# Rotary products read from PSUM, score halves by even and odd windows, and a state-space scan with its decay in PSUM

### Which function is being tuned?

```python
def ssm(u, A_log, W_x, W_dt, b_dt, D_param):
    x_dbl = einsum('bld,ed->ble', u, W_x)
    dt_raw, B_sel, C_sel = split(x_dbl, [64, 80])
    dt = softplus(einsum('blr,dr->bld', dt_raw, W_dt) + b_dt)
    A_bar = exp(dt[..., None] * -exp(A_log))            # 16 states
    dB_u = (dt * u)[..., None] * B_sel[:, :, None, :]
    h[t] = A_bar[t] * h[t - 1] + dB_u[t]                # the scan
    return einsum('bldn,bln->bld', h, C_sel) + u * D_param

for i in range(6):
    # attention: 16 heads of 64, windows of 32, each with the window before it
    q, k, v = split(shift_tokens(x) @ Wqkv[i])
    q, k = l2norm(q) * q_scale[i], l2norm(k) * k_scale[i]
    q = q * cos * scale + rotate_half(q) * sin * scale
    k = k * cos / scale + rotate_half(k) * sin / scale
    sim = where(mask, -big, 8 * q @ k.T)
    x = softmax(sim) @ v @ Wo[i] + x
    # feed-forward
    xn = layernorm(shift_tokens(x)) * g + b
    a, gate = split(xn @ W1 + b1)
    x = (a * gelu(gate)) @ W2 + b2 + x
```

### What was edited?

State-space loop: the whole `dbu` is made by GpSimd from a whole `b_rep`; ScalarE writes the decay to two PSUM banks; the scan is two scans of 512 columns that read it there; the product with C of the state before stands between them.

```diff
-        for n in range(N_ST):
+        def b_keep(n):
             act.wait_ge(S["a_b_mm"], n + 1)
             need(act, S["a_dbu"], n - 1)
-            nc.scalar.activation(halves(b_rep[:, n % 2, BY_DVE:]), ... [:, :, 0:BY_POOL],
-                                 ACT.Copy).then_inc(S["a_b"], 1)
-            need(act, S["a_scan"], n - 1)
-            nc.scalar.activation(a_bar[:, n % 2, :], dt[:, :], ACT.Exp, scale=a_neg[:, n:n + 1])
+            nc.scalar.activation(b_rep[:, n % 2, :], k.banks[:, 4 * BANK:6 * BANK], ACT.Copy).then_inc(S["a_b"], 1)
+        b_keep(0)
+        for n in range(N_ST):
+            if n + 1 < N_ST:
+                b_keep(n + 1)
+            for c in range(NCH):
+                need(act, S["a_scan"], NCH * (n - 1) + c + 1)
+                nc.scalar.activation(bank[c][:, :], dt[:, c * BANK:(c + 1) * BANK], ACT.Exp, scale=a_neg[:, n:n + 1])
...
-            nc.vector.tensor_tensor(dbu[:, n % 2, 0:BY_DVE], dtu[:, 0:BY_DVE], bank[0][:, 0:BY_DVE], ALU.mult)
-            nc.vector.tensor_tensor_scan(h[:, n % 2, :], a_bar[:, n % 2, :], dbu[:, n % 2, :], 0.0, ...)
+            nc.vector.tensor_tensor_scan(h[:, n % 2, at], bank[c][:, :], dbu[:, n % 2, at], start, ...)
+        for n in range(N_ST):
+            scan(n, 0)
+            if n >= 1:
+                by_c(n - 1)
+            scan(n, 1)
...
-            nc.gpsimd.tensor_tensor(dbu[:, n % 2, BY_DVE:], dtu[:, BY_DVE:], b_rep[:, n % 2, BY_DVE:], ALU.mult)
+            nc.gpsimd.tensor_tensor(dbu[:, n % 2, :], dtu[:, :], b_rep[:, n % 2, :], ALU.mult)
```

```diff
-        act_copy(qk_raw[:, u, j * BANK:(j + 1) * BANK], bank[j % 2][:, :])
-    def act_square ... qk_raw;   def pool_square ... qk_raw
+    def square(act, g, n, u, j):
+        nc.scalar.activation(qk_sq[:, j * BANK:(j + 1) * BANK], bank[j % 2][:, :], ACT.Square)
...
-        nc.vector.tensor_scalar(sums, sums, 1e-24, None, ALU.max)
+        nc.scalar.activation(norm_floor[:, :], norm_sq[:, :], ACT.Relu, bias=k.eps[:, 2:3])
...
-    def cos(dve, ...):  nc.vector.tensor_tensor(qk_rot 128x1024, qk_raw, table)
-    def sin(eng, ...):  eng.tensor_tensor(rot_b 128x512, qk_raw, table)          # on GpSimd
+    def cross(dve, g, n, u, j):
+        done(dve, g, "squared%d" % j)
+        raw = by_half(bank[j % 2][:, :])
+        nc.vector.tensor_tensor(by_half(qk_rot[:, u, part]), raw, table(0), ALU.mult)
+        nc.vector.tensor_tensor(by_half(rot_b[:, part]), raw[:, :, ::-1, :], table(2 * DH), ALU.mult)
...
-        nc.vector.tensor_tensor(both, both, rot_b[...], ALU.add)                 # rope
+        nc.gpsimd.tensor_tensor(both, both, rot_b[...], ALU.add)
-        nc.vector.tensor_tensor(heads, heads, rnorm[...].broadcast, ALU.mult)    # unit
+        nc.gpsimd.tensor_tensor(heads, heads, rnorm[:, u, ...].broadcast, ALU.mult)
```

```diff
-            ins = nc.tensor.transpose(..., x_twice[:, w, ...], ident)            # 4 windows
+            ins = nc.tensor.transpose(..., x_a[:, first:first + BLK], ident)     # 2
...
+    def mask_in(act, g, n, u, wb):
+        done(act, g - 1, "shifted1")  or  done(act, g, "shifted0")
+        nc.scalar.activation(scores[:, :], k.mask[:, first, :], ACT.Copy)
     def score(pe, g, n, u, wb):
-        nc.tensor.matmul(bank[4 + wb][:, :], k.ident_bf[:, :], k.mask[:, first, :], start=True, stop=True)
...
-            for hpl in range(2):
-                ins = nc.tensor.matmul(out_bank(u, hpl)[:, w2 * 256:(w2 + 1) * 256], x_keys[...], prob_t[... 64 columns])
+            ins = nc.tensor.matmul(out_bank(u, w2)[:, :], x_keys[64 * w2:64 * w2 + 64, g % 3, wb, :], prob_t[...])
```

```diff
-        nc.tensor.matmul(bank[1][:, 0:1], f_sq[:, :], k.mean[:, 0:1], ...)
+        nc.tensor.matmul(ffn[:, late], k.mean[:, :], f_sq[:, :], ...)
-        f_spread: nc.tensor.matmul(bank[1][:, BLK:2 * BLK], f_rstd.broadcast, ident)
...
-        "vector": [(unit, 3, 1), (shift, 4, 0), (f_norm, 6), (y_keep, 5, dve_copy, 0, 0), (shift, 4, 1),
-                   (f_hidden, 6), (norm2, 2, 1), (f_out, 6), (norm2, 2, 0), (sums, 4), (rope, 2, 0), (rope, 2, 1),
-                   (cos, 1, 0), (cos, 1, 1), (residual, 5), (unit, 2, 0)],
-        "gpsimd": [(sin, 2, 0), (sin, 2, 1), (sin, 2, 3), (rotary_next, 1), (probs, 4), (pool_square, 1, 0),
-                   (pool_square, 1, 1), (sin, 1, 2), (tail, 3)],
-    DEEPEST = 6
+        "tensor": [(attend, 4, 0), (heads_turn, 2, 0), (f_up, 5, "f_gates"), (heads_turn, 2, 1), (attend, 4, 1),
+                   (f_up, 5, "f_values"), (vo, 1), (score, 3, 1), (out, 4, 0), (f_down, 5), (out, 4, 1), (project, 0, 0),
+                   (project, 0, 1), (out, 4, 2), (heads_turn, 2, 2), (out, 4, 3), (heads_turn, 2, 3), (keys_turn, 1),
+                   (project, 0, 2), (f_centre, 4), (prob_turn, 3, 0), (project, 0, 3), (prob_turn, 3, 1), (f_var, 4),
+                   (score, 2, 0)],
+        "scalar": [(prob_keep, 4, act_copy, 1), (f_std, 5), (tables, 5, "gelu_and_others"), (y_keep, 4, act_copy, 0, 1),
+                   (f_gelu, 5), (q_keep, 2, act_copy, 0, 1), (mask_in, 3, 1), (y_keep, 4, act_copy, 1, 1),
+                   (y_keep, 4, act_copy, 1, 0), (tables, 5, "natural_log_exp_and_others"), (q_keep, 2, act_copy, 1, 0),
+                   (vo_keep, 1), (exps, 3), (mask_in, 2, 0), (q_keep, 2, act_copy, 0, 0), (square, 0, 0),
+                   (q_keep, 2, act_copy, 1, 1), (square, 0, 1), (k_keep, 2, act_copy, 2), (norms, 1),
+                   (k_keep, 2, act_copy, 3), (square, 0, 2), (f_square, 4), (keys_keep, 1, act_copy),
+                   (prob_keep, 3, act_copy, 0), (square, 0, 3)],
+        "vector": [(f_norm, 5), (y_keep, 4, dve_copy, 0, 0), (shift, 3, 0), (norm2, 1, 1), (f_hidden, 5), (shift, 3, 1),
+                   (f_out, 5), (sums, 3), (cross, 0, 0), (cross, 0, 1), (residual, 4), (norm2, 0, 0), (cross, 0, 2),
+                   (cross, 0, 3)],
+        "gpsimd": [(rope, 1, 0), (rotary_next, 2), (unit, 2, 1), (rope, 1, 1), (probs, 3), (tail, 3), (unit, 1, 0)],
+    DEEPEST = 5
```

More of the change, by code:

```diff
@@ L12 @@
 from contextlib import ExitStack
+from itertools import product
 import concourse.bass as bass
@@ L35 @@
 EPS = 1e-5
+TINY = 1e-24
 DEPTH = 6
@@ L278, in b_mm @@
             need(pe, S["a_b"], n)
-            need(pe, S["a_dbu_dve"], n)
-            for to, at, cols in ((0, 0, BY_DVE), (4, BY_DVE, BY_POOL), (5, BY_DVE + BY_POOL, BY_POOL)):
-                ins = nc.tensor.matmul(bank[to][:, 0:cols], pick[:, n, :], bc3[:, at:at + cols], start=True, stop=True)
+            for c in range(NCH):
+                ins = nc.tensor.matmul(bank[4 + c][:, :], pick[:, n, :], bc3[:, c * BANK:(c + 1) * BANK], start=True,
+                                       stop=True)
             ins.then_inc(S["a_b_mm"], 1)
@@ L286, in tensor @@
         for n in range(N_ST):
+            if n + 2 < N_ST:
+                b_mm(n + 2)
             need(pe, S["a_hc"], n)
@@ L358, in vector, with scan, by_c @@
         softplus_dve(dve, ch, DVE_PART).then_inc(S["a_dt"], 1)
[L360 to L373, removed]
+        def scan(n, c):
+            at = slice(c * BANK, (c + 1) * BANK)
+            dve.wait_ge(S["a_abar"], NCH * n + c + 1)
+            if c == 0:
+                dve.wait_ge(S["a_dbu"], n + 1)
+                need(dve, S["a_hc"], n - 1)
+                start = 0.0
+            else:
+                dve.wait_ge(S["a_scan"], NCH * n + c)
+                start = h[:, n % 2, at.start - 1:at.start]
+            nc.vector.tensor_tensor_scan(h[:, n % 2, at], bank[c][:, :], dbu[:, n % 2, at], start, ALU.mult,
                                          ALU.add).then_inc(S["a_scan"], 1)
-            if n + 1 < N_ST:
-                own_dbu(n + 1)
-            dve.wait_ge(S["a_scan"], n + 1)
+        def by_c(n):
+            dve.wait_ge(S["a_scan"], NCH * n + NCH)
             need(dve, S["a_y_mm"], n - 1)
@@ L1048, in norm2 @@
         done(dve, g, "squared%d squared%d" % (2 * side, 2 * side + 1))
-        done(dve, g - 1, "norms")
-        sums = norm_sq[:, side * HEADS:(side + 1) * HEADS]
-        nc.vector.tensor_reduce(sums, qk_sq[:, side * INNER:(side + 1) * INNER].rearrange("p (h d) -> p h d", d=DH),
+        done(dve, g - 1, "norm_floors")
+        nc.vector.tensor_reduce(norm_sq[:, side * HEADS:(side + 1) * HEADS], side_of(qk_sq, side),
                                 AX, ALU.add).then_inc(S["sq_summed%d" % side], 1)
-        done(dve, g, "sq_summed%d" % side)
@@ L1054, in norm2 @@
-        nc.vector.tensor_scalar(sums, sums, 1e-24, None, ALU.max).then_inc(S["norm2_%d" % side], 1)
     def norms(act, g, n, u):
-        done(act, g, "norm2_0 norm2_1")
-        nc.scalar.activation(log_norm2[:, :], norm_sq[:, :], ACT.Ln).then_inc(S["norm_logs"], 1)
+        done(act, g, "sq_summed0 sq_summed1")
+        nc.scalar.activation(norm_floor[:, :], norm_sq[:, :], ACT.Relu, bias=k.eps[:, 2:3]).then_inc(S["norm_floors"], 1)
+        done(act, g, "norm_floors")
+        nc.scalar.activation(log_norm2[:, :], norm_floor[:, :], ACT.Ln, bias=k.eps[:, 3:4]).then_inc(S["norm_logs"], 1)
```

(81 more changed lines are left out.)

183 lines of the change are left out of this document (60 added, 123 removed).

### What does the profiler show before the change?

How to read it: one execution, slowest core, us unless ns; L and a number is a source line. 1 busy time by engine, 2 the same in 40 slices (tenths; PEclk the granted TensorE clock), 3 DMA queues, 4 the chain that set the end, 5 groups by cost and what they waited for, 6 DMA issues and landing times.

```text
span 988.8 us, 17517 instructions; the slowest of 8 cores (981.6 to 988.8 us)
## 1 busy us (share of the span) xinstructions
PE 793.6 (80%) x6163; PEld 582.6 (59%) x6163; DVE 786.3 (80%) x1011; ACT 631.4 (64%) x1228; POOL 580.7 (59%) x334
## 2 busy tenths in 40 slices
PE   5366799956856698889888998899888998888896
PEld 2133466624423476667666776677666666666775
DVE  1888411157869999999999999999999999999942
ACT  5544364535163577777777777678776777667764
POOL 1888011116778767687657677677657667667310
PEclk9588799986987799999999999999999999999997
DMA  8800000000000020002100030002100000000000
GB/s 247 268 2 0 1 0 1 1 0 1 1 0 1 1 92 2 1 2 69 46 1 1 24 91 2 1 2 66 49 2 1 7 19 1 2 2 1 2 2 14
DMA packets 9498, 25.30 MB, mean 26 GB/s; under 512 B 2860, under 2 KB 5452, under 8 KB 8292
## 3 DMA queue, kind: packets, MB, share of 16 engines
q1 hardware_dynamic: 9412, 24.18, 8.1%
HBM read 23.85 MB, written 0.33 MB: 24 GB/s over the span
## 4 chain that ended last, share of the span: by engine, by line
PE 34%; DVE 33%; issue 14%; ACT 12%; POOL 5%; DMA 1%; SPq 1%; DVEq 0%; ACTq 0%; POOLq 0%
DVE qk_rot L1077 10%; DVE qk_rot L1101 8%; PE banks L1023 7%; PE banks L1276 6%; PE banks L472 4%; PE banks L458 3%; PE banks L1348 3%; ACT q_z L964 3%; POOL dbu L397 3%; DVE xn L1338 2%; DVE row_max L1200 2%; ACT qk_raw L964 2%; POOL conv_acc L792 1%; ACT gate L1361 1%; ACT y_t L964 1%
## 5 line engine op out<-in xcount | busy, mean ns | idle before, releaser
L1087 POOL TENSOR_TENSOR rot_b<-qk_raw,rot 128x512 f32<-128x512 f32 x120 | 214.3, 1805 | 0.0
L1223 POOL TENSOR_TENSOR prob<-prob,row_inv 128x1024 f32<-128x1024 f32 x30 | 81.1, 2704 | 213.4 <-DVE row_inv L1218 213.4
L1276 PE MATMUL banks<-y_t,w_vo 128*128 128x128 f32 x960 | 129.1, 279 | 11.4 <-ACT y_t L964 11.1
L1276 PEld LDWEIGHTS banks<-y_t,w_vo 128*128 128x128 f32 x960 | 118.7, 193 | 30.4 <-issue 29.2
L1077 DVE TENSOR_TENSOR qk_rot<-qk_raw,rot 128x1024 f32<-128x1024 f32 x60 | 121.6, 2064 | 4.7 <-ACT qk_raw L964 4.7
L1023 PE MATMUL banks<-w_qk,x_a 128*128 128x512 f32 x240 | 115.6, 607 | 6.3 <-ACT qk_raw L964 3.1
L1043 POOL TENSOR_TENSOR qk_sq<-qk_raw 128x512 f32<-128x512 f32 x60 | 118.0, 1984 | 3.6 <-ACT qk_raw L964 3.3
L1094 DVE TENSOR_TENSOR qk_rot<-qk_rot,rot_b 128x1024 f32<-128x1024 f32 x60 | 117.7, 2004 | 0.0
L964 ACT ACTIVATE qk_raw<-banks 128x512 f32<-128x512 f32 x120 | 71.7, 599 | 41.8 <-PE banks L1023 41.8
L1101 DVE TENSOR_TENSOR qk_rot<-qk_rot,rnorm 128x1024 f32<-128x1024 f32 x60 | 93.9, 1604 | 0.8
L1145 PE MATMUL banks<-ident,qk_rot 128*128 128x128 f32 x480 | 70.5, 281 | 16.7 <-DVE qk_rot L1101 15.3
(11 more groups left out here) (192 smaller groups left out, 1690.0 us busy)
## 6 DMA issues: line engine op xcount, KB each, us to landing
w_qk<-in_w_qk SPq DMA_DIRECT2D x6, 1024.0 KB, 12.3
wv_t<-in_wv_t SPq DMA_DIRECT2D x6, 512.0 KB, 5.0
w_o<-in_w_o SPq DMA_DIRECT2D x6, 512.0 KB, 6.8
w_up<-in_w_up SPq DMA_DIRECT2D x1, 2048.0 KB
w_dn<-in_w_dn SPq DMA_DIRECT2D x1, 2048.0 KB
w<-in_w SPq DMA_DIRECT2D x6, 341.0 KB, 3.5
w<-in_w SPq DMA_DIRECT2D x6, 192.0 KB, 3.4
pick<-in_pick SPq DMA_DIRECT2D x1, 768.0 KB, 7.8
```

The source lines that it names most:

```text
L1087: eng.tensor_tensor(side_of(rot_b, side)[:, :, d0:d0 + DH // 2], side_of(qk_raw[:, u, :], side)[:, :, s0:s0 + DH // 2], table.unsqueeze(1) ...
L1223: eng.tensor_tensor(pr, pr, row_inv[:, u, :].unsqueeze(2).broadcast_to([P, 16, DH]), ALU.mult).then_inc(S["probs"], 1)
L1276: ins = nc.tensor.matmul(out_bank(u, 6)[:, 0:BLK], w_vo[:, layer % 2, HP * h2 + 2 * hpp + hpl, :], y_t[:, i, :], start=(i == 0), stop=(i = ...
```

### What were the times without the change?

| | before |
|---|---|
| device time, median of 3 runs | 996.28 us (992.82 to 1016.39) |
| span of the profiled execution, slowest core | 988.8 us (no device time of its own was kept for it; the median above lies 7.5 us over it) |
| spans of the eight cores | 981.6 to 988.8 us |
| mean granted TensorE clock of the dies | 0.934 and 0.937 |
| TensorE busy (matmul) | 793.6 us, 80% |
| VectorE busy | 786.3 us, 80% |
| ScalarE busy | 631.4 us, 64% |
| GpSimd busy | 580.7 us, 59% |

### What was expected?

The prediction took VectorE to bound the layers, busy 627.6 of 660 us. Rounds 3.4 us shorter over thirty-one rounds, some 105 us, and 5 us off the state-space loop led to 886 us, between 850 and 945.

### What happened to the run time?

New time over old: 0.846, so faster.

The changed kernel takes 841.62 us (median of 4 runs, 836.01 to 844.43), against 994.55 us for the kernel before (median of 4 runs). The ratio is 0.846 with a 95% interval of 0.842 to 0.851: 153 us less. Each ratio rests on a kernel's executions without those in which the cores of one die ran some per cent longer at a lower granted clock, while the medians are over all of them. Measured again beside the experiments, the kernel before took 991.2 and 994.1 us, so a difference of three or four microseconds between two kernels means little.

The account below looks back on a forecast made before the run.

Parts of the forecast that it names:

- VectorE bounded the layers and TensorE would come next: Layers: VectorE, busy 627.6 of 660 us, falls to about 15 us per item; TensorE at some 17.5 becomes longest.
- eight products out of PSUM cost 5.5 us per item: Layers, VectorE: eight added products of 512 columns out of PSUM, at 0.69 us each, cost 5.5 us per item.
- GpSimd's new work is 10.8 us per item: Layers: four new GpSimd operations of 1024 columns at 2.70 us, 10.8 us; GpSimd in all 15 or 16 us.
- rounds would last 18.7 us: Layers: engines at 15 to 17.5 us in fixed orders still wait, so a round takes 18.7 us.
- thirty-one rounds each gain 3.4 us: Layers: each round gets 3.4 us shorter, over thirty-one rounds some 105 us.
- the state-space loop gains 5 us: State-space loop, paced by GpSimd: 5 us off for sixteen states, give or take 10.
- the right alternative: State-space loop: if scans out of PSUM disturb GpSimd less, its 1024 columns take 2.7 us, not 4.5.
- The strongest way to the other side: Layers: GpSimd's four operations at its squares' rate, 16 us, rounds of 23, 1020 us; slower by over 2% had chance 0.05.

### Why the prediction had the direction right and the size wrong

The prediction was 886 us, 850 to 945, and 841.6 came. The main cause of the gain is that VectorE's work shrank and moved off GpSimd's way, and what decides this is the place of one operand. Once VectorE's rotary products read their input from SBUF again, and nothing else of the change was undone, the kernel took 1009.0 us, 167 more than the changed kernel and 1.8% more than the kernel before. The operand alone is not the whole: with it in PSUM, but the sum of the rotary products and the product with the inverse norms back on VectorE, the kernel took 901.0 us.

- **That VectorE bounded the layers and TensorE would come next: right.** VectorE was busy 95% of the time from the first to the last projection before; after, TensorE is at 98%. With the sum and the norm product put back on VectorE alone, VectorE was at 98%.
- **That eight products out of PSUM cost 5.5 us per item: right in size.** They took 0.69 and 0.68 us each. The prediction took this price from the row of an instruction that read PSUM as well, without a reason why it should hold beside a busier GpSimd. From SBUF the same products took 1.31 and 1.57 us in the mean.
- **That GpSimd's new work is 10.8 us per item at the 2.70 us of its old product: wrong, and it hides the mechanism.** The four instructions took 8.5 us (two of 2.37, two of 1.90), and the old, untouched product fell from 2.70 to 1.90 us as well. All of GpSimd's work came to 11.0 us per round, where 15 or 16 were forecast. The 2.70 held a wait: a VectorE instruction with two SBUF operands and a GpSimd instruction hold each other up for a whole instruction. The same wait stood in the 2.00 us of VectorE's sums, which took 1.22 us with GpSimd nearly at rest, and in the 2.06 us of its cosine products, whose 1024 columns took 1.4 us as two products from PSUM. The prediction read these means as the price of the work. The Trainium skill has the rule, on the page "SBUF — State Buffer", section "SBUF: two separate sides": the port pair that VectorE and GpSimd share "is an exclusive lock, not a bandwidth split", for VectorE instructions with two SBUF inputs against GpSimd's that read SBUF. The traces agree: 0.68 us of product took 2.38 beside GpSimd's 1.9.
- **That rounds would last 18.7 us, 17.5 of TensorE's work and 1.2 of waits between four engines in fixed orders: this is the term that failed by size.** The round took 17.1 us: TensorE's work was 16.8 and its waits 0.3. So the waits were 0.9 us too high and the work 0.7. Of the 0.7, 0.4 came from dividing a stretch of 660 us by thirty, when it held more than thirty rounds of 21.5 us (TensorE's work before was 18.2 us per round, not 18.6). The rest is that the work fell by 1.4 us, not by 1. That the waits stayed away because the other three engines had room (VectorE was at 84%, ScalarE at 87, GpSimd at 64) fits the numbers, but no run tests it by itself. A wait can also cost clock, though it does not each time. In the kernel with its products from SBUF TensorE waited 2.4 us for VectorE once per round. Behind one of these waits came 4.2 us at a granted clock of 0.59, and in other rounds the clock stayed at 1.00; over the layers it was 0.92, and 0.99 in the changed kernel.
- **That thirty-one rounds each gain 3.4 us: short by 33 us.** The forecast took 22.1 us for a round before and 18.7 after; they were 21.5 and 17.1. The layers gained 138 us: 128.6 in 29 rounds at 4.4 us each, and 9.3 in the drain, one round shorter, which the sum counted only as a round like the others.
- **That the state-space loop gains 5 us: the stage gained 12.** A state fell from 3.99 to 3.02 us. With the decay put back in SBUF alone it took 4.36 us and the kernel 861.3 us. The prediction had the right alternative (2.7 us for GpSimd's product, if scans out of PSUM disturb it less), but gave it half weight; it was 2.35.
- **The strongest way to the other side, GpSimd's four new operations at the rate of its squares, 16 us together and 1020 us in all, did not happen.** The squares' 1.98 us held a wait too: their shortest took 1.04. The kernel with its products from SBUF came to 1009.0 us, near the 1020, but by another way: GpSimd's four operations took 9.3 us there, and VectorE's eight products 6.0 us more per round. That the two numbers lie near each other is luck.

The gains do not add up part by part. The products from SBUF cost 167 us beside a busy GpSimd and 67 us (967.6 against 901.0) beside one that is nearly at rest. What the mask copies are worth is smaller: with the mask put into the scores bank by a matmul again, and not by ScalarE, the kernel took 857.5 us, 16 more. What the new order of the lists, the new score halves and the feed-forward in one bank brought by themselves was not tried.

### What carries over to other kernels?

Before a mean duration on VectorE or GpSimd is used as a price, look at its shortest and its median, and at what the other engine does beside it: here a mean far over the shortest, without idle time before it, was a wait hidden in the row (2.00 us against 1.16 for VectorE's sum). Where both engines are at work, give VectorE at most one SBUF operand, so leave one input in PSUM where a matmul or ScalarE can put it there. In the changed kernel, which does this, VectorE's rotary products and scans and GpSimd's products beside them all stayed within 0.05 us of their shortest time. And test a claimed limit in both directions: adding TensorE work of 0.43 us per round cost 16 us, its length on the chain and a little more. Taking 0.89 us per round away gave back only 0.4, since a wait for one copy by ScalarE lay just beneath.

### What did the runs show of the hardware?

- VectorE's products of 512 float32 columns took 0.68 us from two SBUF operands and 0.68 to 0.69 with one in PSUM, as long as GpSimd rested; the scans of 512 columns took 1.19 and 1.20 us. The place of the operand costs nothing in itself.
- GpSimd's time for 1024 columns depends on its operands: 2.35 to 2.37 us for two full ones, 1.90 where one is a value broadcast over 64 columns; VectorE took 1.22 and 1.21 us for the same two. (The 1.21 is the median; the mean of 1.30 in one run holds waits, the longest row being 2.11.) The Trainium skill, "GPSIMD Engine Reference", section "Engine selection", has GpSimd about twice as slow for instructions with two inputs. The traces agree for two full operands (1.94 times) and show 1.6 times for the broadcast one.
- GpSimd's copy of 256 columns, with one input, is held up as well: its median was 1.39 us in the kernel before, where VectorE's sums and products read two SBUF operands, and 0.40 in the changed kernel.
- A bf16 matmul of 512 columns has a row of 0.38 us but a share of 0.22 us in the chain between other matmuls.
